# A Mamba layer and an expert layer on one core: ScalarE's base copy, softplus exponential and GpSimd's steps moved, last state sum ahead of the norm's transposes

### What does this kernel compute?

```python
x1 = layernorm(x)                                # then a residual layer on it
xn = layer_norm(x1, ln_g, ln_b)
u, z = split(xn @ in_proj_w)
u = silu(depthwise_causal_conv(u, conv_w, conv_b))
dt, Bm, Cm = split(u @ x_proj_w)
delta = softplus(dt @ dt_proj_w + dt_proj_b)
h[t] = exp(delta[t] * A) * h[t-1] + delta[t] * Bm[t] * u[t]      # scan over t
y[t] = sum_n(h[t] * Cm[t]) + D * u[t]
x2 = x + x1 + (y * silu(z)) @ out_proj_w
# then a second layer: the best of 8 experts for each row, an MLP of 128 -> 512 -> 128
```

### What was edited?

ScalarE: `base_out`, four small activations, goes from tile 12 of the next chunk (tile 6 where no chunk f+2 is prepared) to tile 26 of its own; the softplus part is split, its exp and 1+e at tile 13 and the two table loads, log and -1 at tile 18 instead of 16, where the SiLU work of chunk f+2 goes too; `bc_out` moves from tile 6 to 4 and `norm_out` from 8 to 9. GpSimd: the four softplus steps ahead of groups 2, 3, 4, 5 become one ahead of group 3, two ahead of 4, one ahead of 5. TensorE: in chunks 1 to 6 `sum_states(f - 1, 3)` goes from group 1, behind `spread_w(f, 2)`, to group 0, ahead of `transpose_x(f + 2)` and `project_delta(f + 1)`.

```diff
--- before.py
+++ after.py
@@ -384,8 +384,9 @@
 
             def body(f, first, second, finish):
                 for gr in range(G):
-                    if 2 <= gr < 6 and second:
-                        softplus_step(f + 1, gr - 2)
+                    if 3 <= gr < 6 and second:
+                        for step in ((0,), (1, 2), (3,))[gr - 3]:
+                            softplus_step(f + 1, step)
                     if gr == 6 and second:
                         mul_group(f + 1)
                     pool.wait_ge(scan_done, K * f + J * gr + J)
@@ -614,7 +615,7 @@
                     a.activation(relu[:, half, :], pa[1 - half][:, :], ACT.Relu,
                                  bias=dt_bias[:, half:half + 1]).then_inc(dact_done, 1)
 
-            def softplus_logs(n):
+            def softplus_exps(n):
                 act.wait_ge(dact_done, 2 * n + 2)
                 a.activation(e[:, :, :], ln[:, :, :], ACT.Exp, scale=-1.0).then_inc(e_ready, 1)
                 act.wait_ge(e_ready, n + 1)
@@ -623,6 +624,8 @@
                         act.wait_ge(drep_landed[gr], 16 * S * n)
                     act.wait_ge(w_ready, n)
                 a.activation(delta[:, :, :], e[:, :, :], ACT.Identity, bias=1.0).then_inc(one_plus_ready, 1)
+
+            def softplus_logs(n):
                 a.preload_act_table_set("natural_log")
                 if isinstance(n, int) and n == 0:
                     a.activation(ln[:, :, :], e[:, :, :], ACT.Ln, bias=1.0).then_inc(first_ln, 1)
@@ -670,6 +673,7 @@
             bc_out(0)
             norm_out(1)
             softplus_parts(0)
+            softplus_exps(0)
             softplus_logs(0)
             to_silu()
             silu_z(0, 0, y_ps)
@@ -707,25 +711,27 @@
                     exp_tile(f, k)
                     if first and k == 5:
                         normalise(f + 2)
-                    if second and k == 6:
+                    if second and k == 4:
                         bc_out(f + 1)
-                    if first and k == 8:
+                    if first and k == 9:
                         norm_out(f + 2)
                     if second and k == 11:
                         softplus_parts(f + 1)
-                    if second and k == 16:
+                    if second and k == 13:
+                        softplus_exps(f + 1)
+                    if second and k == 18:
                         softplus_logs(f + 1)
-                    if finish and k == (12 if first else 6):
-                        base_out(f - 1)
+                    if k == 26:
+                        base_out(f)
                     if finish and k == 28:
                         x1_out(f - 1)
-                    if first and k == 16:
+                    if first and k == 18:
                         to_silu()
                         silu_u(f + 2, 0)
                         silu_u(f + 2, 1)
                         silu_z(f + 2, 0)
                         silu_z(f + 2, 1)
-                    if second and k == 16:
+                    if second and k == 18:
                         to_exp()
                     if not first:
                         for gr in range(G):
@@ -736,7 +742,6 @@
                                 if k == min(J * gr + 8 + n % 2, K - 1):
                                     turned_out(n)
             walk(act, body)
-            base_out(CHUNKS - 1)
             x1_out(CHUNKS - 1)
 
         @block.tensor
@@ -893,10 +898,12 @@
                         spread_w(f, gr + 1)
                     if second and gr == 0:
                         project_bc_dt(f + 1)
+                        if finish:
+                            sum_states(f - 1, 3)
                         if first:
                             transpose_x(f + 2)
                         project_delta(f + 1, first)
-                    if finish and gr == 1:
+                    if finish and not second and gr == 1:
                         sum_states(f - 1, 3)
                     if first and gr in (1, 2):
                         project_u(f + 2, gr - 1)
```

### What did one profiled run look like?

One profiled execution on the slowest core, in us unless ns is written; L12 is line 12 of the kernel. 1 busy time (PEld: TensorE's weight loads), 2 busy tenths in 40 slices (PEclk: granted clock), 3 DMA queues, 4 the chain that ended last, 5 costly groups with the idle time before them and its releaser, 6 DMA issues. The chain is left out here.

```text
span 672.9 us, 8887 instructions
## 1 busy us (share of the span) xinstructions
PE 485.0 (72%) x1985; PEld 234.8 (35%) x1985; DVE 557.3 (83%) x948; ACT 378.1 (56%) x660; POOL 507.5 (75%) x289
## 2 busy tenths in 40 slices
PE   0896757986885898588689757777885514888783
PEld 0342212331241233133123212323441413887773
DVE  2459999989989998998999899999997583665553
ACT  1489845962984687298377729635651102665552
POOL 5503799799979969988996997999655444777774
PEclk9997977977897797789789778987897755999998
DMA  7074514604612461360245136536302397887760
GB/s 184 4 154 101 126 44 102 127 12 92 130 34 57 97 115 23 90 139 17 66 100 103 31 87 182 96 90 160 143 0 125 132 265 266 318 292 293 269 226 17
DMA packets 47308, 82.53 MB, mean 123 GB/s; under 512 B 9453, under 2 KB 18993, under 8 KB 47024
## 3 DMA queue, kind: packets, MB, share of 16 engines
q1 hardware_dynamic: 42752, 76.51, 42.3%
q0 software_dynamic: 2496, 4.76, 2.9%
q10 hardware_dynamic: 2032, 0.95, 0.7%
HBM read 31.46 MB, written 9.45 MB: 61 GB/s over the span
## 5 line engine op out<-in xcount | busy, mean ns | idle before, releaser
L401 POOL TENSOR_TENSOR h<-h,bc_rep 128x2048 f32<-128x2048 f32 x64 | 289.8, 4528 | 12.3 <-POOL carry L393 12.3
L491 DVE TENSOR_TENSOR_SCAN h<-da,carry,dbu 128x512 f32<-128x512 f32 x228 | 279.0, 1263 | 13.8 <-ACT da L660 9.1
L821 PE MATMUL y_ps<-h,gather 128*32 128x512 f32 x512 | 152.0, 749 | 60.5 <-POOL h L401 60.5
L660 ACT ACTIVATE da<-delta_rep,a_rep 128x512 f32<-128x512 f32 x228 | 150.0, 713 | 27.8 <-DVE h L491 27.2
L476 DVE TENSOR_TENSOR dbu<-w_ps,bc_rep 128x512 f32<-128x512 f32 x228 | 145.1, 682 | 0.0
L821 PEld LDWEIGHTS y_ps<-h,gather 128*32 128x32 f32 x512 | 32.8, 134 | 178.2 <-issue 102.8
L803 PE MATMUL w_ps<-w,spread 128*128 (+1 forms) x114 | 64.3, 648 | 17.6 <-DVE dbu L476 17.0
L764 PE MATMUL pa<-xn_t,w_tap 128*128 (+1 forms) x128 | 61.0, 624 | 1.7 <-ACT xn_t L576 1.0
L1155 POOL DMA_INDIRECT rows<-x_rows,id_in x39 | 38.0, 975 | 21.5 <-issue 11.0
L1166 POOL DMA_INDIRECT out<-done_rows,id_out x39 | 39.7, 1018 | 17.3 <-issue 9.6
L1293 DVE TENSOR_SCALAR xhat<-rows 128x128 f32<-128x128 f32 x39 | 14.3, 366 | 38.2 <-DMA rows<-x_rows,id_in 38.0
(11 more groups left out here) (193 smaller groups left out, 717.6 us busy)
## 6 DMA issues: line engine op xcount, KB each, us to landing
now<-record SPq DMA_DIRECT2D x39, 579.0 KB, 3.7
bc_rep<-bc_scratch SPq DMA_DIRECT2D x32, 512.0 KB, 10.3
delta_rep<-delta SPq DMA_DIRECT2D x256, 64.0 KB, 2.0
record<-w_turned SPq DMA_DIRECT2D x2, 2048.0 KB, 11.1
x_rows<-x_ext SPq DMA_DIRECT2D x4, 532.0 KB, 8.3
x_ext<-in_L_attn_x SPq DMA_DIRECT2D x4, 512.0 KB, 9.6
xn_t<-in_L_ffn_W SPq DMA_DIRECT2D x1, 2048.0 KB, 9.6
w_turned<-xn_t SPq DMA_DIRECT2D x1, 2048.0 KB, 14.1
```

What stands on the lines that cost most here:

```text
L401: g.tensor_tensor(hk, hk, c_rep, ALU.mult).then_inc(hc_done, J)
L491: v.tensor_tensor_scan(h[:, k % H_RING, :], da_bank[k][:, :] if on_pool(f, k) else da[:, k % DA_RING, :], dbu_pool[:, k, :] if on_pool(f, ...
L660: a.activation(da_bank[k][:, :] if on_pool(f, k) else da[:, k % DA_RING, :], delta_rep[:, gr, :], ACT.Exp, scale=a_rep[:, gr, j:j + 1]).th ...
L821: last = t.matmul(y_ps[half][DG * q:DG * q + DG, :], gather[:, :], h[:, k % H_RING, :], start=False, stop=(j == J - 1))
```

### How fast was the old version?

| what | value |
|---|---|
| timed runs | 675.05, 676.85, 677.0 us, median 676.85 |
| profiled execution: own time / span | 674.67 / 672.9 us |
| busy: VectorE (DVE), GpSimd (POOL), TensorE (PE), ScalarE (ACT) | 557.3, 507.5, 485.0, 378.1 us |
| scan of a tile, and `dbu` of a tile (DVE) | 1263 ns, 682 ns |
| `h` times C of a group (POOL) | 4528 ns, 64 times |
| GpSimd's first softplus step, one a chunk: first and last start of 7 | 74.3 and 420.1 us |
| scans of tiles 10 and 11 of the chunk from 283.4 us | 301.26 to 303.70 us |
| a sum of a pair of groups on TensorE that began after 6.08 us of idle time (276.37 us) | 5.95 us |
| mean granted TensorE clock 276 to 283 / 283 to 286 / 286 to 290 / 290 to 293 / 293 to 297 us | 0.64 / 1.00 / 0.74 / 0.78 / 1.00 |

### What was expected?

It took VectorE and a ring through GpSimd, lengthened by the early sum to 58.2 us or more against 57.6, as the bound; 2 us a chunk over five chunks, less 2 us at the ends, gave +8 us: 685 us, range 674 to 695.

### What happened to the run time?

Run time went up by 2.7%.

| | before | after |
|---|---|---|
| timed, median | 675.96 us (675.05 to 677.0) | 694.19 us (693.7 to 694.77) |
| profiled execution: own time / span | 674.67 / 672.9 us | 694.77 / 693.0 us |
| start of the last scan of the last chunk | 511.0 us | 530.8 us |
| VectorE's waits on other engines inside the chunks | 13.8 us | 33.7 us |

The ratio after to before is 1.027, with a 95% interval of 1.0247 to 1.0292: 18.2 us slower. The last scan starts 19.8 us later, so all of it is lost in the chunks, and VectorE's waits grow by 19.9 us there. One of the kernels of the experiments took one of two times from execution to execution of the same build, 674.4 to 677.2 us or 694.2 to 696.2 us.

What follows compares the result with a forecast made beforehand.

Steps and rivals of the forecast that it cites:

- the direction: Whole kernel: slower, by 8 us; chance 0.67 slower, 0.13 within 0.3%, 0.2 faster by over 0.3%.
- the ring: GpSimd's chain, the early sum through the spread, tiles 8 to 11: 42.3 + 7.8 + 7.9 + 0.2 = 58.2 us or more.
- GpSimd's part: GpSimd's gapless work in a chunk, from its first wait's end to its last group multiplied: about 42.3 us.
- the way from its last product to tile 8's multiply: Sum 3.63, transposes 1.11, norm_out 0.76, about 2.1 to the spread's end; with handoffs 7.8 us.
- the term for the clock: TensorE after some 5 us idle: sum 2.3 us longer, slower transposes and projections up to 1 us more.
- the slow sum: TensorE's early sum after some 5 us of idle time: would add 2.3 us.
- the slower followers: Transposes and projections behind the early sum on TensorE: slower by up to 1 us.
- the longer ring: A chunk's chain through GpSimd and the early sum: 58.2 us or more, 0.6 over today's 57.6 us.
- five chunks and 2 us off for the ends: Loss of 2 us a chunk over five chunks, 2 us less in the chunks at the ends: +8 us.
- what the change takes away: VectorE's wait for ScalarE, up to 1.7 us a chunk, 9.1 in all, and its 0.66 us wait for the sum.
- The strongest way to the other side: Sum runs before GpSimd's chain binds, VectorE's 2.4 us of waits go in six chunks: 663 us; chance faster 0.2.

### Why the change made the kernel slower, and where the prediction fell short

- **The main cause.** The kernel became 18.2 us slower since TensorE's last sum of a chunk was put where TensorE has been idle for 5.7 us, at the tail of GpSimd's chain, and ahead of all that tile 8 needs. It ran there at a granted clock of 0.56, in 6.39 us instead of 3.63, and VectorE waited 4.8 to 5.4 us for tile 8's spread in the middle chunks. With the sum put back alone the kernel took 673.94 us, so the sum's early place costs 20.3 us, and the other moves give 2.4 us back. With six matmuls that nobody reads put into the idle time, the sum took 3.63 us and the kernel 679.10 us: 15.1 of the 20.3 us hang on the clock. The other 5.2 us stayed with the sum at full clock and are the order itself; with tile 8's spread put ahead of the sum as well (676.19 us) 2.2 of them were left, now as a wait for tile 12's spread.
- **Right: the direction and the ring.** The prediction saw a ring: GpSimd's work from its first wait to its last group, then sum, transposes, `norm_out`, delta matmul and spread, then tiles 8 to 11. At the full clock it made 58.2 us of it; with the idle time filled a middle chunk measured 58.30 to 58.68 us. That the two are so near is in part luck: in the chunk of 58.30 us GpSimd's part took 42.9 us and not 42.3, and the way from its last product to tile 8's multiply 7.45 us and not 7.8. GpSimd's 42.3 us was worked out with the mean chunk of 57.6 us, while a middle chunk of the kernel before takes 58.05, so the ring was 0.15 us above it and not 0.6.
- **Wrong: the term for the clock.** The prediction had read a sum of 5.95 us after 6.08 us of idle time, priced the slow sum at 2.3 us and the slower followers at up to 1 us more, and then took 2 us a chunk in all. With 0.6 us of that for the longer ring, 1.4 were left for the clock, and no reason was given for the cut. Measured, the clock cost 2.75 to 3.13 us a chunk (61.43 against 58.30 to 58.68 with the idle time filled), and the sum alone was 2.76 us longer than the 3.63 of the ring. The clock did not fall in some of the chunks only: the six early sums took 5.93 us in the first and 6.35 to 6.40 us in the other five. Over five chunks this term alone was 7 to 9 us too small, most of the way from the +8 us forecast to the +18.2 measured. The whole of the prediction's own terms, 58.2 + 2.3 + 1 = 61.5 us, is close to the 61.43 measured, but by luck: the slower followers did not come (transposes 0.66 us, the clock back at 1.00), and GpSimd's part was 43.26 us and not 42.3.
- **Wrong: five chunks and 2 us off for the ends.** Of the 19.9 us of waits that came, 16.0 lie in the five chunks (3.2 us each, for 2 forecast). The sixth chunk with the early sum has no transposes, but VectorE waited 3.86 us there too, and the first and last chunks saved nothing of note: 5.9 us more than forecast.
- **Half right: what the change takes away.** The 9.1 us of waits for ScalarE fell to 0.4 us. But with the sum put back alone, 13.7 us of waits for the sum stood in their place (4.7 before), as `norm_out` came a tile later and the delta matmul behind it ran at a granted clock of 0.50, in 2.08 us. The whole yield of the moves on ScalarE and GpSimd was 2.4 us. With the early sum they are worth 20 us: with the sum's move alone the kernel took 714.15 us, with ScalarE's long visit late by a wait in `norm_out`, GpSimd waiting up to 12.2 us for it and VectorE 3.4 us for `da`.
- **The strongest way to the other side,** that the sum would run before GpSimd's chain binds and VectorE's waits would go for nothing, 663 us, did not happen: in the changed kernel the sum started 0.06 us after GpSimd's last product (299.07 and 299.01 us), and no kernel with an early sum was faster than 674 us.

The Trainium skill, page "TensorE: Matmul & The Clock Gate", section "HAM oscillation — how this bites in real kernels", tells of a loop in which each round's wait lets the clock fall, so that every round starts slow. This trace agrees: the early sum took 6.35 to 6.40 us, and not 3.63, in each of the five chunks from the second on.

### What carries over to other kernels?

When a matmul group is moved to where its engine waits for another, price it at the duration of a row that followed as long an idle time, and in full, in every round: here such a row was at hand (5.95 us after 6.08 us of idle time), and the sum took 6.39. Before a step is moved ahead in an in-order engine, list what of the bounding engine stands behind it, and add up the ring that this closes. A wait taken out is a gain only if nothing else moves later: here 9.1 us of waits for ScalarE went, and 9.0 us more of waits for the sum came. If the idle time can't be avoided, a few matmuls without a reader in it are a cheap test of what the clock costs.

### What did the runs show of the hardware?

- Six added float32 matmuls of 128x512 (5.31 us) in 5.7 us of idle time: the granted clock was 1.00 over them and over the sum behind them, and the kernel was 15.1 us faster than without them.
- The kernel with the spread ahead of the sum had two times 19 us apart, in seven and six executions of one build; in both long executions that were profiled the convolution ran at the low clock after only 2.74 us of idle time, while after the same 2.74 us, with the earlier idle time filled, it ran at 1.00 and took 3.70 us. The idle time just ahead of a group does not tell its clock alone: with the idle time filled and tile 8's spread behind the sum, the convolution took 5.39 us after only 1.88 us of idle time.
- The middle chunks took 58.05 us in the kernel before and in the one with the sum put back, though VectorE waits at other places in it, and 58.1 with the idle time filled and the spread ahead; they took 61.4 us in the changed kernel and in the long executions of the one with the spread ahead. Why the lengths repeat is not shown, so adding up a ring explains a length here only together with the durations measured in it.
